# Routing stage with new instruction orders, gate to scatters one step nearer, padding from two queues, and the first expert family written out

## What was changed

On all engines the routing step's operations stand in another order. The operations from the gate product to the scatters work on a chunk one step younger (LAG 5 becomes 4, 6 becomes 5). VectorE's operation u is taken apart: its small first part, nb0, stands early, the four large ones later. SyncE pads the eight lists of family 0 and ScalarE those of family 1, each list by straight code in place of SyncE's loop over all 16. The first family's units are straight code, with constant counts in the waits; the second keeps its loop.

Of the orders the diff shows TensorE's. ScalarE's step was exp, r0, xT, y, relu 0, yT, r3, relu 1, w, relu 2, relu 3, r5, vT, v; it is now exp, xT, r0, y, r3, relu 0, yT, vT, relu 1, w, relu 2, r5, relu 3, v. VectorE's was moments_t, weights, u, moments_xa, xab, x, logit, slots, state, nb3, best, mix, moments_x, xa, nb5, place; it is now moments_t, xab, slots, nb0, moments_xa, weights, x, u, state, nb3, mix, moments_x, logit, best, nb5, xa, place.

```diff
@@ -226,10 +226,7 @@
                 step(lambda lag: Unit(unroll, i, first + k - lag))
         return first + rounds * unroll
 
-    for s in range(depth):
-        step(known(s))
-    done = steady(depth, FAM_UNITS)
-    for s in range(done, FAM_UNITS + reach):
+    for s in range(FAM_UNITS + reach):
         step(known(s))
     done = steady(FAM_UNITS + reach, UNITS)
     for s in range(done, UNITS + reach):
...
             LAG = {"moments_t": 0, "r0": 0, "u": 0, "y": 0, "turn_y": 0, "yT": 0, "state": 0, "mix": 0, "z": 0, "xa": 0,
                    "moments_xa": 1, "r3": 1, "nb3": 1, "xab": 1, "w": 1, "turn_w": 1, "xT": 2, "fc1": 2, "relu": 2, "fc2": 2,
-                   "x": 3, "moments_x": 3, "r5": 3, "nb5": 3, "v": 3, "turn_v": 4, "vT": 4, "gate": 5, "logit": 5, "best": 5,
-                   "rank": 5, "place": 5, "exp": 6, "weights": 6, "slots": 6, "scatter": 6}
+                   "x": 3, "moments_x": 3, "r5": 3, "nb5": 3, "v": 3, "turn_v": 4, "vT": 4, "gate": 4, "logit": 4, "best": 4,
+                   "rank": 4, "place": 4, "exp": 5, "weights": 5, "slots": 5, "scatter": 5}
...
+
+            def pad_lists(eng, family):
+
+                for e in range(EXPERTS):
+                    of = EXPERTS * family + e
+                    first = eng.value_load(pad_row[0:1, of:of + 1], min_val=0, max_val=2 * FAMILY - PADS)
+                    eng.dma_start(lists[bass.ds(first, PADS), :], c_pads[PADS * e:PADS * e + PADS, :]).then_inc(pads, 16)
...
                     sp.wait_ge(r_step, 1)
-                    for family in range(2):
-                        with sp.Fori(0, EXPERTS) as e:
-                            first = sp.value_load(pad_row[0:1, bass.ds(e + EXPERTS * family, 1)], min_val=0, max_val=2 * FAMILY - PADS)
-                            sp.dma_start(lists[bass.ds(first, PADS), :], c_pads[bass.ds(e * PADS, PADS), :]).then_inc(pads, 16)
+                    pad_lists(sp, 0)
                     sp.wait_ge(pads, 16 * LISTS)
...
+                        if t := at(LAG["turn_y"]):
+                            wait(pe, s["y_ready"], t.count(1, 1))
+                            freed(pe, s["yT_ready"], t, 1)
+                            for j in range(CHUNK):
+                                mm = nc.tensor.transpose(b_y[:, P * j:P * j + P], y[t.slot(2)][:, j, :], ident)
+                            mm.then_inc(s["y_turned"], 1)
+                        if t := at(LAG["fc1"]):
+                            fc1(t, 1)
+                        if t := at(LAG["fc1"]):
+                            fc1(t, 2)
                         if t := at(LAG["gate"]):
                             wait(pe, s["vT_ready"], t.count(1, 1))
                             freed(pe, s["place_ready"], t, 1)
@@ -1109,15 +1120,16 @@
                                 mm = nc.tensor.matmul(b_g[:, EXPERTS * j:EXPERTS * j + EXPERTS], vT[t.slot(2)][:, P * j:P * j + P],
                                                       wg_sb[:, :], start=True, stop=True)
                             mm.then_inc(s["gate_done"], 1)
-                        if t := at(LAG["turn_y"]):
-                            wait(pe, s["y_ready"], t.count(1, 1))
-                            freed(pe, s["yT_ready"], t, 1)
-                            for j in range(CHUNK):
-                                mm = nc.tensor.transpose(b_y[:, P * j:P * j + P], y[t.slot(2)][:, j, :], ident)
-                            mm.then_inc(s["y_turned"], 1)
                         if t := at(LAG["fc1"]):
-                            for f in range(1, FB):
-                                fc1(t, f)
+                            fc1(t, 3)
+                        if t := at(LAG["z"]):
+                            freed(pe, s["xa_ready"], t, 1)
+                            bias_to(b_z[:, :], "b_lin")
+                            wait(pe, s["mix_ready"], t.count(1, 1))
+                            for j in range(CHUNK):
+                                mm = nc.tensor.matmul(b_z[:, P * j:P * j + P], mixT[t.slot(2)][:, P * j:P * j + P],
+                                                      wT[:, LIN_B, :], start=False, stop=(j == CHUNK - 1))
+                            mm.then_inc(s["z_done"], 1)
                         if t := at(LAG["rank"]):
 
                             a = t.slot(2)
@@ -1132,14 +1144,6 @@
                                 mm = nc.tensor.matmul(b_g[:, 64 + LISTS * j:128], ones[:, :], seen(CHUNK - j),
                                                       start=False, stop=(j == CHUNK - 1))
                             mm.then_inc(s["rank_done"], 1)
-                        if t := at(LAG["z"]):
-                            freed(pe, s["xa_ready"], t, 1)
-                            bias_to(b_z[:, :], "b_lin")
-                            wait(pe, s["mix_ready"], t.count(1, 1))
-                            for j in range(CHUNK):
-                                mm = nc.tensor.matmul(b_z[:, P * j:P * j + P], mixT[t.slot(2)][:, P * j:P * j + P],
-                                                      wT[:, LIN_B, :], start=False, stop=(j == CHUNK - 1))
-                            mm.then_inc(s["z_done"], 1)
                         if t := at(LAG["turn_w"]):
                             wait(pe, s["w_ready"], t.count(1, 1))
                             freed(pe, s["wT_ready"], t, 1)
...
                     run_all(CHUNKS, DEPTH, step)
+
+                    act.wait_ge(r_step, 1)
+                    pad_lists(act, 1)
 
```

More of the change, by code:

```diff
@@ L1111, in step @@
                             mm.then_inc(s["gate_done"], 1)
-                        if t := at(LAG["turn_y"]):
-                            wait(pe, s["y_ready"], t.count(1, 1))
-                            freed(pe, s["yT_ready"], t, 1)
-                            for j in range(CHUNK):
-                                mm = nc.tensor.transpose(b_y[:, P * j:P * j + P], y[t.slot(2)][:, j, :], ident)
-                            mm.then_inc(s["y_turned"], 1)
-                        if t := at(LAG["fc1"]):
-                            for f in range(1, FB):
-                                fc1(t, f)
+                        if t := at(LAG["fc1"]):
+                            fc1(t, 3)
[3 more added lines that the diff above has]
+                            wait(pe, s["mix_ready"], t.count(1, 1))
+                            for j in range(CHUNK):
+                                mm = nc.tensor.matmul(b_z[:, P * j:P * j + P], mixT[t.slot(2)][:, P * j:P * j + P],
+                                                      wT[:, LIN_B, :], start=False, stop=(j == CHUNK - 1))
+                            mm.then_inc(s["z_done"], 1)
                         if t := at(LAG["rank"]):
@@ L1191, in step @@
                             nc.scalar.activation(flat(ex[t.slot(2)][:, :, :]), flat(exd[t.slot(2)][:, :, :]), ACT.Exp).then_inc(s["ex_ready"], 1)
+                        if t := at(LAG["xT"]):
+                            wait(act, s["w_turned"], t.count(1, 1))
+                            freed(act, s["fc1_done"], t, 2, FB)
+                            nc.scalar.activation(xT[t.slot(2)][:, :], b_w[:, :], ACT.Identity, bias=cols["beta2"][0][:, 0:1],
+                                                 scale=cols["g2"][0][:, 0:1]).then_inc(s["wT_ready"], 1)
                         if t := at(LAG["r0"]):
@@ L1196, in step @@
                                   s["var0_ready"], s["lvar0_ready"], s["r0_ready"], t)
[L1197 to L1201, removed]
                         if t := at(LAG["y"]):
@@ L1210, in step @@
                             last.then_inc(s["y_ready"], 1)
+                        if t := at(LAG["r3"]):
+                            freed(act, s["w_ready"], t, 2)
+                            rsqrt([v[:, :, 1] for v in mv3], [v[:, :] for v in lvar3], [v[:, :] for v in r3],
+                                  s["mv3_ready"], s["lvar3_ready"], s["r3_ready"], t, eps_col[:, 0:1])
                         if t := at(LAG["relu"]):
@@ L1219, in step @@
                                                  scale=alpha_g1[:, 0:1]).then_inc(s["yT_ready"], 1)
[L1220 to L1223, removed]
+                        if t := at(LAG["vT"]):
+                            wait(act, s["v_turned"], t.count(1, 1))
+                            freed(act, s["gate_done"], t, 2)
+                            nc.scalar.activation(vT[t.slot(2)][:, :], b_v[:, :], ACT.Copy).then_inc(s["vT_ready"], 1)
                         if t := at(LAG["relu"]):
@@ L1236, in step @@
                             relu(t, 2)
-                            relu(t, 3)
                         if t := at(LAG["r5"]):
@@ L1241, in step @@
                                   s["mv5_ready"], s["lvar5_ready"], s["r5_ready"], t, eps_col[:, 0:1])
[L1242 to L1245, removed]
+                        if t := at(LAG["relu"]):
+                            relu(t, 3)
                         if t := at(LAG["v"]):
@@ L1290, in step @@
```

(70 more changed lines are left out.)

## The program it belongs to

```python
x = window_attention_block(x)          # swin layer over 16 images of 32x32x128
t = x.reshape(16, 1024, 128)           # 16384 tokens of 128 channels
# second layer: S = image index (16), decay mix over images, then an MLP of 512
r = ln(t)
r = r + W_decay @ (ln(r) * g1 + beta1) @ w_lin.T + b_lin      # W_decay: causal over images, rows sum to 1
r = r + relu((ln(r) * g2 + beta2) @ w1.T + b1) @ w2.T + b2
t = t + r
# mixture of experts on v = ln(t)
gate = softmax(v @ Wg)                                  # 8 experts
topv, topi = top_k(gate, 2)
topv = topv / (topv.sum(-1) + 1e-6)
for e in range(8):
    out += (gelu(v @ W1[e] + b1[e]) @ W2[e] + b2[e]) * scores[:, e]    # scores: topv at topi, else 0
t = t + out
```

## Where the time went without the edit

| | us |
|---|---|
| measured, median of 3 runs | 1951.62 (1950.95 to 1953.09) |
| profiled execution, its own time | 1959.61 |
| span of its profile | 1956.9 |
| TensorE busy | 1759.9 (90%) |
| VectorE busy | 1490.2 (76%) |
| ScalarE busy | 1348.5 (69%) |
| GpSimd busy | 1335.9 (68%) |

### Profiler output for the unedited kernel

The page is one execution under the profiler, slowest core; times in us unless marked ns, Lnnn a source line. Parts: engine busy times, 40 slices in busy tenths (PEclk is TensorE's granted clock), DMA queues, the critical chain, the costliest instruction groups (busy, mean ns, idle before and its releaser), DMA issues. The chain is left out here.

```text
span 1956.9 us, 60973 instructions
## 1 busy us (share of the span) xinstructions
PE 1759.9 (90%) x17447; PEld 1424.0 (73%) x17448; DVE 1490.2 (76%) x5372; ACT 1348.5 (69%) x3191; POOL 1335.9 (68%) x1723
## 2 busy tenths in 40 slices
PE   1999999999999989998599999996299999999993
PEld 1577777777677669997366666664299889999993
DVE  4588888888888859998589999996277767766672
ACT  0488888888888855553498888884276667666661
POOL 2488888888888837778126666667455445788887
PEclk7599999999999979999699999997599999999997
DMA  2000000000000020000001132111322222455553
GB/s 68 14 16 13 13 13 13 13 13 14 14 14 13 5 88 1 0 0 0 11 17 46 46 98 79 46 46 58 87 77 74 69 67 75 75 74 74 75 71 32
DMA packets 84852, 79.45 MB, mean 41 GB/s; under 512 B 15722, under 2 KB 75314, under 8 KB 84370
## 3 DMA queue, kind: packets, MB, share of 16 engines
q0 software_dynamic: 33184, 35.95, 9.2%
q1 hardware_dynamic: 48828, 40.23, 7.2%
q10 hardware_dynamic: 2678, 1.49, 0.3%
HBM read 41.64 MB, written 42.40 MB: 43 GB/s over the span
## 5 line engine op out<-in xcount | busy, mean ns | idle before, releaser
L1462 POOL DMA_INDIRECT lists<-b_listed,b_slots x256 | 258.1, 1008 | 200.3 <-DVE b_slots L1340 130.7
L1630 POOL DMA_INDIRECT out_dram<-c_yw,c_ids x142 | 223.4, 1573 | 44.2 <-issue 36.3
L1628 POOL DMA_INDIRECT out_dram<-c_yw,c_ids x142 | 138.2, 973 | 150.2 <-DVE c_yw L1602 128.0
L1560 ACT ACTIVATE c_hT<-s_bank,b_all 128x256 f32<-128x256 f32 x284 | 120.2, 471 | 147.5 <-PE s_bank L1530 145.4
L832 POOL TENSOR_TENSOR qm<-qkT,qmask 128x256 f32<-128x256 f32 x256 | 161.1, 629 | 31.0 <-ACT qkT L720 31.0
L796 DVE TENSOR_TENSOR prob<-s_bank,bias_tab 128x1024 f32<-128x1024 f32 x128 | 155.4, 1214 | 0.8 <-PE s_bank L655 0.8
L686 PE MATMUL s_bank<-qm,km 64*128 64x256 f32 x1024 | 149.5, 412 | 0.0
L739 ACT ACTIVATE root<-s_bank 128x1024 bf16<-128x1024 f32 x128 | 131.2, 1025 | 23.0 <-PE s_bank L686 16.2
L626 PE MATMUL bank<-vx,prob 128*64 128x18 f32 x4096 | 144.9, 214 | 0.0
L626 PEld LDWEIGHTS bank<-vx,prob 128*64 128x64 f32 x4096 | 132.1, 140 | 16.4 <-issue 1.7
L816 POOL TENSOR_SCALAR o_hat<-o_p,mv,rstd 128x128 f32<-128x128 f32 x128 | 101.7, 795 | 55.9 <-ACT rstd L711 55.8
(11 more groups left out here) (259 smaller groups left out, 5287.4 us busy)
## 6 DMA issues: line engine op xcount, KB each, us to landing
c_rowsin<-lists SPq DMA_DIRECT2D x142, 132.0 KB
out_dram<-c_yw,c_ids POOLq DMA_INDIRECT x284
lists<-b_listed,b_slots POOLq DMA_INDIRECT x256, 2.3
x_in<-in_x_dram SPq DMA_DIRECT2D x48, 64.0 KB
x_in<-in_x_dram SPq DMA_DIRECT2D x48, 48.0 KB
lists<-in_c_pads_dram SPq DMA_DIRECT2D x2, 1056.0 KB, 7.2
lists<-in_c_pads_dram SPq DMA_DIRECT2D x16, 132.0 KB, 2.5
out_dram<-in_c_pads_dram SPq DMA_DIRECT2D x1, 2048.0 KB, 15.3
```

The costliest lines, as they stand in the source:

```text
L1462: pool.indirect_dma_start(lists, bass.IndirectOffsetOnAxis(ap=slots[t.slot(4)][:, 2 * j + k:2 * j + k + 1], axis=0), listed[t.slot(4)][:, ...
L1560: nc.scalar.activation(hT[a][:, f, :], b_h[f], ACT.Gelu, bias=b1_all[:, bass.ds(e * FB + f, 1)]).then_inc(s["h_ready"], 1)
L1628: pool.indirect_dma_start(out, target, yw[t.slot(YW)][:, j, :], None).then_inc(added[t.slot(4)], 16)
L1630: pool.indirect_dma_start(out, target, yw[t.slot(YW)][:, j, :], None, compute_op=ALU.add).then_inc(added[t.slot(4)], 16)
```

## Measured

Faster: a run takes 1.3% less time than it did.

The changed kernel took 1927.26 us (median of 3 runs, 1925.02 to 1933.77), the kernel before 1951.62 us: 24.4 us less, ratio 0.9868 with a 95% interval of 0.9842 to 0.9894. The forecast was 1929 us.

What follows compares the result with a forecast made beforehand. TensorE was taken to bound the full steps, GpSimd's scatters the drain, and loop turns to cost the first family: 1951.6 - 3 - 10.5 - 9 = 1929.1 us. Predicted 1929 us, 8 times in 10 between 1917 and 1942.

Steps and rivals of the forecast that it cites:

- The full steps, counted as 3 us with 12 us as the most: Routing stage's full steps: TensorE bounds them, its idle time in some 320 us is about 12 us; 3 us counted.
- The drain, counted as 10.5 us: End of the routing stage: GpSimd's back-to-back scatters set it; slots one step nearer move the train up by 10.5 us.
- The padding that would stand in the way: Drain: sixteen copies take 25 us, ending near 1391 or 1387 against scatters near 1383; two queues take it off the path.
- The first family, counted as 9 us: First expert family: about 3 and 2.5 us lost at two loop turns, about 3.5 us more nearby; 9 us gained.
- The second family, counted as unchanged: Second expert family: GpSimd's additions are saturated but start when the first family is done, so the gain passes through.
- The way in which the prediction saw the time end slower: Full steps: TensorE waits for VectorE between gate, rank and product z, 1 us in each of 32 steps; 1964 us, slower 0.05.

## Afterwards

### Why the prediction came out right, and which of its steps did not

The full steps are the part of the routing stage in which every engine has work of every kind, the drain is its end, from the last full step to the first unit of the experts. The forecast, 1929 us for a measured 1927.26, is within 2 us. It counted 3 us for the full steps, 10.5 for the drain, 9 for the first expert family and nothing for the second: 22.5 in all. The trace shows 12.0, 11.9 and 12.4 us gained and 11.8 us lost. The total is near by luck: gains that were counted 13.8 us too low in all and a loss of 11.8 us that was not seen nearly cancel.

The main cause of the 24 us is the routing stage. Its full steps went from 371.6 to 359.6 us and its drain from 93.9 to 82.0 us, 23.9 us together. With the operations from gate to scatters moved one step farther again, and nothing else, the full steps stayed at 358.1 us and the drain went back to 92.1 us, the time to 1938.13 us; so the orders make the steps shorter and the nearer step makes the drain shorter. Writing out the first family brought nothing that shows in the sum: with its loop put back the kernel took 1929.12 us, 25.2 us less than before where the changed kernel is 24.4 us less.

**The full steps, counted as 3 us with 12 us as the most: mis-sized, it was 12.0 us.** The prediction gave no reason for taking a quarter of its bound, and the bound itself, TensorE's idle share, was no bound. TensorE was busy 57.78 of 60 us, and the prediction took the other 2.22 us for all there was to be had; that 12 us were measured is a coincidence. For the same work, about 1850 matmuls, the stretch went from 300 to 290 us; idle time gave 3.6 us of that, and 6.4 us came out of the busy time, whose records overlap and hold waits. The weight loads worked 206.9 us before and 206.7 us after and waited 93 and 83 us, the whole gain. The waits that shrank were in the profile before: 26 us for the one-hot rows, 23 us for the relu and 9 us for the mix, in 300 us.

**The drain, counted as 10.5 us: right in its mechanism.** The scatters run one after another at 1.26 us, the last of them sets the start of the next stage, and the train starts a step earlier. It is 11.9 us, of which 10.1 us go with the nearer step, as the run with that step put back shows; the other 1.8 us came with the new orders.

**The padding that would stand in the way, about 4 us without the second queue: wrong.** With all sixteen copies on SyncE, in straight code, they took 20.6 us to issue, the last was out before the last scatter had started, and the drain stayed at 82.1 us. The prediction took the rate of the old loop (1.6 us a copy) for that of any sixteen copies; from straight code it is 1.29 us. It also set the end of the copies against the start of the last scatter, while the stage ended 7.7 to 7.9 us after that start, in the kernel before and in the changed one, and the copies landed 2.1 to 3.0 us after the last was issued. So at its own rate, too, the padding would not have stood in the way: issued by 1387 us it lands, as an estimate from these times, by 1389 or 1390 us, and the stage can end only 7.7 us after a last scatter at 1382.5. What the old loop would have cost in the changed kernel was not tried; an estimate from the traces (issue from 1340.6 for 26.83 us, landed 2.1 to 3.0 us later, stage end at 1369.9 us) gives 0 to 0.5 us.

**The first family, counted as 9 us: right in its mechanism, 12.4 us in size.** With its loop back it took 279.3 us again in place of 267.2 us.

**The second family, counted as unchanged: wrong, it lost 11.8 us.** The prediction took GpSimd's additions for saturated whatever came ahead. They are saturated only as long as the units arrive: at each of the loop's three turns VectorE now stood still for 5.5 to 5.8 us, TensorE waited 5.4 to 6.1 us for it and ran at half clock (0.50) for the 5 us behind each of the first two, and GpSimd's waits for results rose from 4.9 to 15.1 us. With the first family's loop put back the gaps were 2.9 to 3.1 us and the second family took 265.5 us: writing out the first had moved the second's loop to another place in VectorE's code. With both families written out the second took 265.0 us; with 48 small memsets ahead of the stage, in idle time, and all else the same, it took 265.5 us as well and the gaps were gone, 1919.55 us in all. So what was lost hangs on where the loop lies in the code, and not on what it does. In the first gap two instruction packets of 8 KB move; with the 48 memsets none moves from 1692 to 1855 us, through all three turns. The Trainium skill, "Runtime: NRT & Kernel Launch", section "Instruction fetch mechanics", says that a taken branch whose target is outside the current window makes the engine wait for a DMA of that code. The trace agrees with that: the gaps come only at the loop's turns and go away, with the packets, when the code is moved. The same section gives 16 KiB blocks of 256 instructions. Here the measurement counts: on the queue that moves in VectorE's gaps the packets are 8 KB, and code moved by 128 instructions kept gaps of 5.3 to 5.6 us. By which rule a place gives 0, 3 or 5.5 us stays open.

The way in which the prediction saw the time end slower, TensorE waiting 1 us more for VectorE in each step, did not come: in about 25 steps the wait of the rank product for VectorE's one-hot rows fell from 26.2 to 11.7 us and that of product z for VectorE's mix from 8.7 us to nothing, although VectorE's busy share rose from 93% to 96%. The gate product did get a new wait, 12.8 us, but for ScalarE, and it is smaller than what was saved.

### What to carry to other kernels

Read what an engine still has to give from its waits, weight loads among them, and not from the idle share of its matmuls: here the gain (12.0 us) was as large as all the idle time while two thirds of that idle time were still there. Here a hardware loop's turn stopped VectorE for 0, 3 or 5.5 us by where its body lies in the engine's code, so an edit ahead of a loop can move its price; look at the gaps at the turns after every change, and move the code by a few idle instructions or write the loop out. A queue that is always busy hides short gaps of the engines that feed it (3 us here cost the second family nothing) and not longer ones (5.5 us cost 4 us each).

### What the runs showed of the hardware that was not expected

- Moving VectorE's code by 48 instructions changed 11 us of the second family (276.6 to 265.5 us), by 128 instructions 2 us (274.7 us). VectorE's gap at the first turn of the second family was 0.2 us with the code moved by 48 and in the kernel before; at the turns of both families it was 2.65 to 3.1 us with the first family's loop put back, and 5.2 to 5.8 us in the changed kernel and the others with its code layout.
- ScalarE stands still at turns too: 3.18, 3.10 and 2.92 us in the second family of the kernel before, 3.24, 3.18 and 3.09 us with all padding from SyncE, where VectorE's gaps are there as well and 38 instruction packets move in place of 23.
- TensorE's clock: in the first family of the kernel before, a gap of TensorE of 3.2 us left the granted clock at 1.00 in the 5 us behind; after the gap of 3.4 us at the next turn the mean of the 5 us was 0.69. After the gaps of 6.1 and 5.6 us in the second family of the changed kernel it was at 0.50, the lower of its two levels, for the 5 us behind.
- SyncE issued a padding copy of 132 KB every 1.68 us from a loop with a counted address (26.83 us for sixteen) and every 1.29 us from straight code (20.6 us for sixteen).
- While VectorE split the expert weights (operations of 2.27 and 4.42 us), two of GpSimd's scatters took 2.77 and 4.86 us in place of 0.96 in the changed kernel, and as long in the one before (2.76 and 4.87 us).
